# Graph attention: half of the masks made from the adjacency in the second pair of heads too

## What was changed

Masks of row block 0 are made from the adjacency and stored in the first pair of heads, as before. Those of row block 1 are made in the first pair, but not stored; the adjacency of block 1 is read again in the second pair, the masks are made again, and they are stored there. The second pair loads only block 0's masks from DRAM; the third and fourth pair load both.

```diff
-def load_adj(sp, sh, adj_rows, n, g, b, k):
+def load_adj(sp, sh, adj_rows, n, g, b, k, second=False):
-    if due(n):
+    groups = adj_rows.shape[0]
+    if second:
+        sp.wait_ge(sh.part_made, PARTS * (groups - 1 + n) + (k + 1))
+    elif due(n):
         sp.wait_ge(sh.part_made, PARTS * (QB * (n - 1) + b) + (k + 1))
...
-def make_part(nc, pool, sh, n, b, k):
+def make_part(nc, pool, sh, n, b, k, second=False, groups=0):
...
     if due(n):
-        pool.wait_ge(sh.mask_stored[b], 16 * n)
+        if b == 0:
+            pool.wait_ge(sh.mask_stored[0], 16 * n)
+        elif second and due(n - groups):
+            pool.wait_ge(sh.mask_stored[1], 16 * (n - groups))
...
-def finish_mask(nc, pool, sh, masks, n, g, b):
+def finish_mask(nc, pool, sh, masks, n, g, b, second=False):
...
-    pool.wait_ge(sh.mask_ready[b], 32 * (n + 1))
-    pool.sem_inc(sh.pool_held, 1)
-    pool.dma_start(masks[g, b], sh.mask[b][:]).then_inc(sh.mask_stored[b], 16)
+    if b == 0 or second:
+        pool.wait_ge(sh.mask_ready[b], 32 * (n + 1))
+        pool.sem_inc(sh.pool_held, 1)
+        pool.dma_start(masks[g, b], sh.mask[b][:]).then_inc(sh.mask_stored[b], 16)
...
                 def next_adj(b, k):
-                    if made:
-                        load_adj(sp, sh, adj_rows, i + 1, nxt[1], b, k)
+                    if b in made:
+                        load_adj(sp, sh, adj_rows, i + 1, nxt[1], b, k, second=len(made) == 1)
                 def next_mask(b, k):
-                    if nxt is not None and not made:
-                        load_mask(sp, sh, scr["mask"], i + 1, nxt[1], b, k, first=first_load and k == 0)
+                    if nxt is not None and b not in made:
+                        load_mask(sp, sh, scr["mask"], i + 1, nxt[1], b, k, first=b in first_load and k == 0)
...
+            both, one = (0, 1), (1,)
...
-            round_(GROUPS - 1, 0, GROUPS - 1, nxt=(1, 0), new_k=True, first_load=True)
-            with sp.Fori(1, PAIRS - 1) as p:
+            round_(GROUPS - 1, 0, GROUPS - 1, nxt=(1, 0), new_k=True, made=one, first_load=(0,))
+            round_(GROUPS, 1, 0, new_v=True, nxt=(1, 1), made=one)
+            with sp.Fori(1, GROUPS - 1) as g:
+                round_(GROUPS + g, 1, g, nxt=(1, g + 1), made=one)
+            round_(2 * GROUPS - 1, 1, GROUPS - 1, nxt=(2, 0), new_k=True, first_load=(1,))
+            with sp.Fori(2, PAIRS - 1) as p:
...
+            def parts_and_mask(i, g):
+                second_parts(i, 1)
+                second_part(i, 2, 0)
+                make_part(nc, pool, sh, i + 1, 1, 0, second=True, groups=GROUPS)
+                second_part(i, 2, 1)
+                for k in (1, 2, 3):
+                    make_part(nc, pool, sh, i + 1, 1, k, second=True, groups=GROUPS)
+                finish_mask(nc, pool, sh, scr["mask"], i + 1, g, 1, second=True)
...
-            round_(GROUPS - 1, GROUPS - 2, tiles(x))
-            round_(GROUPS, GROUPS - 1, tiles(x))
-            with pool.Fori(GROUPS + 1, NORMED + 1) as i:
+            round_(GROUPS - 1, GROUPS - 2, tiles(x), one_mask=0)
+            round_(GROUPS, GROUPS - 1, tiles(x), one_mask=1)
+            with pool.Fori(GROUPS + 1, 2 * GROUPS - 1) as i:
+                round_(i, i - (GROUPS + 1), y_tiles, one_mask=i - (GROUPS - 1))
+            with pool.Fori(2 * GROUPS - 1, NORMED + 1) as i:
```

More of the change, by code:

```diff
@@ L112, in make_part @@
                             ALU.add, ALU.mult).then_inc(sh.part_made, 1)
-def finish_mask(nc, pool, sh, masks, n, g, b):
+def finish_mask(nc, pool, sh, masks, n, g, b, second=False):
     diag = sh.mask[b][:, bass.ds(g * QB * P + b * P, P)]
-    pool.wait_ge(sh.part_made, PARTS * (QB * n + b + 1))
+    blocks = masks.shape[0] + n if second else QB * n + b
+    pool.wait_ge(sh.part_made, PARTS * (blocks + 1))
     pool.sem_inc(sh.pool_held, 1)
-    done = DIAG * (QB * n + b)
+    done = DIAG * blocks
     nc.gpsimd.tensor_tensor(sh.over[:], diag, sh.ident[:], ALU.mult).then_inc(sh.diag_done, 1)
@@ L633, in turn_row, with round_ @@
                         then(n)
-            def round_(i, p, g, new_v=False, nxt=None, new_k=False, first=False, made=False, first_load=False):
+            def round_(i, p, g, new_v=False, nxt=None, new_k=False, first=False, made=(), first_load=()):
                 def next_adj(b, k):
-                    if made:
-                        load_adj(sp, sh, adj_rows, i + 1, nxt[1], b, k)
+                    if b in made:
+                        load_adj(sp, sh, adj_rows, i + 1, nxt[1], b, k, second=len(made) == 1)
                 def next_mask(b, k):
-                    if nxt is not None and not made:
-                        load_mask(sp, sh, scr["mask"], i + 1, nxt[1], b, k, first=first_load and k == 0)
+                    if nxt is not None and b not in made:
+                        load_mask(sp, sh, scr["mask"], i + 1, nxt[1], b, k, first=b in first_load and k == 0)
                 def last_row_loads(n):
@@ L698, in _ @@
                 load_v(0, h)
-            round_(0, 0, 0, nxt=(0, 1), first=True, made=True)
-            round_(1, 0, 1, nxt=(0, 2), made=True)
+            both, one = (0, 1), (1,)
+            round_(0, 0, 0, nxt=(0, 1), first=True, made=both)
+            round_(1, 0, 1, nxt=(0, 2), made=both)
             with sp.Fori(2, GROUPS - 1) as g:
-                round_(g, 0, g, nxt=(0, g + 1), made=True)
-            round_(GROUPS - 1, 0, GROUPS - 1, nxt=(1, 0), new_k=True, first_load=True)
-            with sp.Fori(1, PAIRS - 1) as p:
+                round_(g, 0, g, nxt=(0, g + 1), made=both)
+            round_(GROUPS - 1, 0, GROUPS - 1, nxt=(1, 0), new_k=True, made=one, first_load=(0,))
[4 more added lines that the diff above has]
+            with sp.Fori(2, PAIRS - 1) as p:
                 round_(p * GROUPS, p, 0, new_v=True, nxt=(p, 1))
@@ L778, in parts_and_masks, with round_ @@
                 finish_mask(nc, pool, sh, scr["mask"], i + 1, i + 1, 1)
-            def round_(i, g, before=None, keep=True, norming=False, masks=False, scoring=True, first=False):
+            def parts_and_mask(i, g):
[6 more added lines that the diff above has]
+                finish_mask(nc, pool, sh, scr["mask"], i + 1, g, 1, second=True)
+            def round_(i, g, before=None, keep=True, norming=False, masks=False, one_mask=None, scoring=True,
+                       first=False):
                 if not first:
@@ L790, in round_ @@
                     parts_and_masks(i)
+                elif one_mask is not None:
+                    parts_and_mask(i, one_mask)
                 elif scoring:
```

## The program it belongs to

```python
adj = jnp.maximum(adjacency_matrix, jnp.eye(n))
keys, queries, values = (jnp.einsum('nj,hjk->hnk', node_matrix, W) for W in (Wks, Wqs, Wvs))
atts = jnp.einsum('hqk,hmk->hqm', queries, keys) / key_dim ** 0.5
atts = atts - 1e+16 * (1.0 - adj)[None, :, :]
atts = jax.nn.softmax(atts, axis=-1)
out = jnp.einsum('hqm,hmk,hko->qo', atts, values, Wo)
x = _layernorm(x + out, axis=-1)
```

## The kernel as it stood

| | before |
|---|---|
| median of 3 runs | 2957.67 us (2953.43 to 2970.71) |
| the profiled execution: its time, its span | 2953.07 us, 2951.5 us |
| PE busy | 2732.1 us (93%) |
| ACT, DVE busy | 2282.1 us (77%), 2221.1 us (75%) |
| POOL busy | 1427.5 us (48%) |
| DMA: moved, mean rate | 590.41 MB, 200 GB/s |

### Its profile

How to read it: one execution, slowest core, us unless ns; L and a number is a source line. 1 busy time by engine, 2 the same in 40 slices (tenths; PEclk the granted TensorE clock), 3 DMA queues, 4 the chain that set the end, 5 groups by cost and what they waited for, 6 DMA issues and landing times.

```text
span 2951.5 us, 75530 instructions
## 1 busy us (share of the span) xinstructions
PE 2732.1 (93%) x19430; PEld 2084.2 (71%) x19430; DVE 2221.1 (75%) x6348; ACT 2282.1 (77%) x3414; POOL 1427.5 (48%) x946
## 2 busy tenths in 40 slices
PE   7986989898888899999999899999998999999997
PEld 4433767676666677777777677777776777777776
DVE  4335667676766788888888688888887888888885
ACT  2545666676767788888888688888887889889886
POOL 1005666666666444544444354444444455555454
PEclk9998999999999999999999999999999999999999
DMA  4788999999999989888889988888889988788884
GB/s 152 258 292 228 223 229 237 241 239 237 232 238 235 231 185 188 188 184 186 183 180 191 226 183 185 184 182 178 181 182 223 200 174 170 169 181 176 182 173 97
DMA packets 1223364, 590.41 MB, mean 200 GB/s; under 512 B 1105824, under 2 KB 1156000, under 8 KB 1217440
## 3 DMA queue, kind: packets, MB, share of 16 engines
q1 hardware_dynamic: 1207328, 518.71, 80.7%
q0 software_dynamic: 16000, 71.31, 7.8%
HBM read 229.11 MB, written 88.08 MB: 107 GB/s over the span
## 4 chain that ended last, share of the span: by engine, by line
PE 57%; SPq 17%; issue 6%; ACT 4%; DMA 4%; DVE 1%; POOL 0%; ACTq 0%; DVEq 0%; POOLq 0%
SPq L625 13%; PE ps_s L829 12%; PE ps_s L834 11%; PE ps_oy L882 10%; PE ps_t L849 10%; PE ps_oy L867 5%; PE ps_oy L858 5%; PE ps_oy L891 3%; DMA turned<-part 3%; SPq L85 2%; ACT row_f L927 1%; DMA mask<-mask_scr 1%; SPq L76 1%; ACT row_t L931 1%; ACT part L941 1%
## 5 line engine op out<-in xcount | busy, mean ns | idle before, releaser
L726 POOL TENSOR_TENSOR part<-row_f,part 128x1024 f16<-128x1024 f32 x512 | 1095.0, 2143 | 867.0 <-ACT part L941 865.7
L829 PE MATMUL ps_s<-k_sb,q_sb 128*128 128x512 f32 x2048 | 1008.3, 492 | 122.3 <-DVE ext L1012 84.3
L1012 DVE CUSTOM_DVE_ANT_0 row_t<-ps_s,mask 128x512 f32<-128x512 f32 x1024 | 702.9, 687 | 398.8 <-PE ps_s L834 309.9
L927 ACT ACTIVATE row_f<-row_f,nmax 128x1024 f32<-128x1024 f32 x512 | 588.6, 1150 | 396.4 <-DVE nmax L1024 396.2
L882 PE MATMUL ps_oy<-turned,v_sb 128*128 128x256 f16 x4096 | 792.3, 276 | 59.6 <-DMA turned<-part 59.5
L834 PE MATMUL ps_s<-kx_sb,qx_sb 128*128 128x256 bf16 x4096 | 817.6, 282 | 0.0
L1012 DVE CUSTOM_DVE_ANT_0 row_f<-ps_s,mask 128x512 f32<-128x512 f32 x1024 | 683.7, 686 | 171.1 <-PE ps_s L834 75.3
L1032 DVE TENSOR_TENSOR low_w<-ps_t,high_w 128x512 f16<-128x512 f32 x1024 | 702.5, 686 | 10.8 <-ACT high_w L949 8.2
L949 ACT CAST high_w<-ps_t 128x512 f16<-128x512 f32 x1024 | 565.3, 575 | 126.5 <-PE ps_t L849 125.0
L849 PE MATMUL ps_t<-ident,row_t 128*128 128x128 f32 x4096 | 625.7, 276 | 1.9 <-ACT row_t L931 1.8
L829 PEld LDWEIGHTS ps_s<-k_sb,q_sb 128*128 128x128 f32 x2048 | 395.0, 193 | 217.0 <-DVE ext L1012 144.9
(11 more groups left out here) (73 smaller groups left out, 1419.4 us busy)
## 6 DMA issues: line engine op xcount, KB each, us to landing
mask<-mask_scr SPq DMA_DIRECT2D x192, 512.0 KB, 4.4
stage<-in_adj_dram SPq DMA_DIRECT2D x128, 512.0 KB, 5.4
mask_scr<-mask POOLq DMA_DIRECT2D x32, 1024.0 KB, 6.3
turned<-part SPq DMA_TRANSPOSE x1024, 3.9
y_scr<-total POOLq DMA_DIRECT2D x48, 256.0 KB, 6.0
total<-y_scr POOLq DMA_DIRECT2D x48, 256.0 KB, 4.3
q_scr<-high SPq DMA_DIRECT2D x32, 256.0 KB, 2.2
v_scr<-v_f SPq DMA_DIRECT2D x8, 1024.0 KB, 4.2
```

What stands on the lines that cost most here:

```text
L726: nc.gpsimd.tensor_tensor(part[1][u % 2][:, cols], row_f[u % 2][:, cols], part[0][u % 2][:, cols], ALU.subtract).then_inc(second_done, 1)
L829: nc.tensor.matmul(ps_s[s % S_RING][:], q_sb[h][:, b * P:(b + 1) * P], k_sb[:, c * S_W:(c + 1) * S_W], start=True, stop=False)
L927: nc.scalar.activation(tile, tile, ACT.Exp, bias=nmax[:, u:u + 1], scale=-1.0, accum_out=sums[:, u, k:k + 1]).then_inc(f_done, 1)
L1012: nc.vector.tensor_tensor_reduce(row[:, at * S_W:(at + 1) * S_W], ps_s[m % S_RING][:], mask[b][:, c * S_W:(c + 1) * S_W], 1.0, 3e38, ALU.a ...
```

## On the chip

Change in run time: +0.53%.

The change made the kernel slower: 2973.12 us, median of 20 runs (2954.32 to 2986.16), against 2953.06 us before (20 runs, 2933.05 to 2970.71). The recorded ratio is 1.0053, with a 95% interval of 1.0032 to 1.0073; the two medians alone are 1.0068 apart. The profiled execution took 2969.41 us, with a span of 2967.8 us; before it was 2953.07 and 2951.5 us.

What follows compares the result with a forecast made beforehand. DMA was taken to bound the first pair and TensorE the later ones, with little DMA time to spare. 48 us less and 30 us more made 18 us off 2957.7, about 2939 us, 8 times in 10 between 2914 and 2968.

Steps and rivals of the forecast that it cites:

- The rows: Profile before: first pair limited by DMA, share 1.00 to 1.03; from the second pair TensorE, busy 198.3 of 200 us.
- The bytes: Whole kernel: DMA moves 16 MB more; second-pair rounds read 2 MB adjacency in place of 1 MB masks, storing 1 MB.
- The first term: First pair, DMA-limited: a 1 MB store leaves each of fifteen rounds at 3.2 us per MB, 48 us less.
- The second term: Second pair: 40.3 us of DMA against 38.6 of TensorE, taken as 40.5 us a round; 30 us more.
- GpSimd was rightly ruled out as the limit: Second pair: GpSimd is busy 97.6 of 200 us; four mask parts a round add some 4 us.
- The rival: Second pair: adjacency reads delay transposing transfers, rounds reach 43 us, 70 us more against 48 less, 2980 us; slower by over 0.5%: 0.12.

## Looking back

### Why the prediction was wrong

The prediction was 2939 us (2914 to 2968), faster; measured were 2973.12 us, slower by 0.53%. The main cause is the second pair of heads, which became 54.0 us longer (633.3 to 687.3 us), because of the place at which SyncE's queue issues the added adjacency reads: among and ahead of transposing transfers that TensorE needs soon after, which then land late. Two runs show it: with the reads alone taken out, and the mask work and the store left in, the second pair took 632.6 us; with the same reads issued one row of scores earlier it took 642.1 us and the whole kernel 2931.61 us, 0.9943 of the kernel before.

- *The rows were read rightly.* Before the change the DMA share is 1.02 in the first pair, and TensorE is busy 198.3 of 200 us in the second.
- *The bytes were right.* The adjacency reads went from 128 to 192 of 512 KB, the mask loads from 192 to 160, and the 32 stores of 1 MB stayed.
- *The first term, 48 us less in the first pair, was too large.* It booked 3.2 us per MB stored, taken from the difference of two kinds of round. The profile shows 28.3 us, some 1.9 us for each of the fifteen stores (32 us by the means of several profiles). With 1 MB a round less read instead, the first pair got 58.2 us shorter, 3.9 us per MB. So the price had mixed cheap stores with dear reads. Why a read was dearer there stays open: with half of block 1's adjacency left unread TensorE waited 28.6 us from 500 to 900 us for transposing transfers, against 22.8 us before, and what fell was its wait for VectorE to take scores out of PSUM, from 26.4 to 5.4 us.
- *The second term, 30 us more in the second pair, is the step that failed.* It took the larger of two busy times, 40.3 us of DMA against 38.6 us of TensorE, and a little more for two engines near full: 40.5 us a round. In the middle of the pair a round took 42.1 us, and the pair as a whole 54.0 us more, with the DMA share at 0.91, so the bytes weren't the limit. The step left out latency: a transposing transfer issued behind a mask load and an adjacency read landed after 6.41 us, where the median had been 3.5 us and the longest 5.2, and TensorE waited 28.7 us in 400 us, in 19 stops, for such transfers and for those of another row, and not once before. When the reads were issued earlier, the share was 1.03, a round in the middle took 39.5 us (162 score matmuls in 200 us), and the pair cost 8.8 us more than before. So the sum was too high for the good place of the reads and too low for the bad one.
- *Together the two terms gave the wrong sign.* In the profiles the first fell short by 19.7 us and the second ran over by 24.0 us. The start and the last two pairs took 9.4 us less, and the span grew by 16.3 us. With either miss alone the kernel would have come out a few us faster.
- *GpSimd was rightly ruled out as the limit.* With its mask work left out and the reads and the store kept, the second pair still took 675.2 us, so the work costs at most some 12 us of the 54, and the whole kernel was as slow as with it (1.0051 of the kernel before).
- *The rival was named and given too little.* The prediction's way to the other side was that the reads delay the transposing transfers and rounds go to 43 us, 2980 us in all. That mechanism is what happened; slower by over 0.5% had been given 0.12. That 2980 us came so near is in part luck: its 70 us more for the second pair and its 48 us less for the first were both too large (54.0 and 28.3 measured), and the two errors nearly cancel. A sign of it stood in the kernel before. In the first pair, where more is read, TensorE waited for transposing transfers too (PE's wait from 500 to 900 us: total, times, longest):

```profile
PE ps_oy L882 <- DMA turned<-part: 22.8, 11, 3.8
```

The parts of the 54.0 us don't add up one by one. The reads alone cost 15.6 us; with mask making 21.6, with the store 41.9, with both 54.0. These are single profiles, and the steps of 6.0 and 12.1 us for mask making are within the scatter seen in the first pair (up to 15.5 us between kernels that do the same work there). Mask making and store without the reads cost nothing (632.6 us). All of these kernels also load 1 MB of masks a round less in this pair than the kernel before, so each cost is net of that.

By which path the store makes TensorE stop a second time in a round once the reads are there stays open. That stop waits for a transfer of the round's last row, which the store goes out beside and no adjacency read stands right ahead of (landed after 5.16 us). With the store beside the same transfers, the second stop was gone both without the reads and with the reads a row earlier.

The Trainium skill, in "DMA: Bandwidth & Descriptors", section "Queues, rings and completion order", says that a DMA engine consumes the descriptors of one queue in their order, and takes packets in turn from the queues that have work. By that rule a transposing transfer starts behind the descriptors of a read issued ahead of it on the same queue, and takes turns with a store from another. The trace agrees with the first half at one of the two stops (6.41 us behind two such loads, 3.5 us the median before); no run here isolates the second half.

### What to carry to other kernels

Here a stretch with spare DMA share (0.89) was no safe place for more bytes: before moving some into such a stretch, look at which transfers come right behind the new ones in the issuing queue, and who waits for them. A price per MB read from the difference of two stages holds for that mix of transfers alone; price reads and stores apart (3.9 and 1.9 us here). And when a stretch gets slower while no engine and no DMA is full, try another place for the issues before giving up the change: here four issues a round, one row earlier, turned 0.5% slower into 0.6% faster.

### What the runs showed of the hardware

The DMA share of about 1.0 in the first pair stayed the same when 1 MB a round of stores was taken out (725.5 us, share 1.00, 225 GB/s) and when 1 MB of reads was (695.6 us, 1.00, 231 GB/s), but the time that they gave back differed by a factor of two (28.3 and 58.2 us). Here a full share told that the engines were kept occupied, not what a byte of each kind was worth. A store of 1 MB in every round, in place of 1 MB of mask loads, was free in the second pair (632.6 us against 633.3) as long as the reads weren't there. And later transfers did not mean more waiting: with the reads a row earlier the transposing transfers took a median of 4.5 us to land, against 4.1 us with the change, while TensorE's waits for them fell from 28.7 to 6.3 us in 400 us.
